# LoRA-A and gate columns joined to W, a reciprocal by exp(-ln), and down products held for the tail

## The chip, the cores and the metric

The kernel runs on the 8 cores of one Trainium2 chip. The cores exchange nothing: two cores share a sequence of 1024 tokens, and each makes 512 of them. The time is device microseconds (us) of the slowest core.

## The reference

Three layers follow one another on x of 4 x 1024 x 512. The first and the third are the same FFN with a mixture of LoRA experts, the second is attention-like with running sums. All is float32.

```python
def ffn(x):                          # x + 0.5 * ffn(layernorm(x)), first and last
    base = x @ W.T + b               # 512 -> 512
    logits = x @ gate_w.T + gate_b   # 8 experts
    top, idx = top_k(logits, 2); gates = softmax(top)
    xA = einsum('nd,erd->ner', x, lora_A)     # 8 experts of rank 16: 128 columns
    return base + sum over the two experts of gates * (xA @ lora_B)

def attn(x):                         # x + attn(layernorm(x)), between them
    q, k, v = split(rms(x) @ w_qkv.T); q = rms(q); k = rms(k)
    w = exp(k)
    y = sigmoid(q) * cumsum(w * v) / (cumsum(w) + 1e-6)      # along the 1024 tokens
    u, g = split(y @ w_swiglu.T)                             # 512 -> 2 x 2048
    return x + u * silu(g) @ w_out.T                         # 2048 -> 512
```

## The kernel before

**Tiles and products.** A core works on tiles of 128 tokens. Tiles 4 to 7 are its own 512 tokens (the body), tiles 0 to 3 the 512 tokens before them, which it needs for the running sums alone. A float32 product is made as three products of float32r parts: the names end in hh (high part of the tokens by high part of the weights), hl and lh. Each has four matmuls, one for every 128 rows of the 512 that are summed. Weights are split into `res_hi` and `res_lo` (ScalarE rounds, VectorE or GpSimd subtracts).

**Stage 1** makes the first FFN, then q, k, v, the running sums and y, for eight tiles. On every engine the order is written out by hand as words such as `Whh:5`, in `PE_STAGE1` to `SP_STAGE1` (lines 73 to 110); an engine takes them one after another and waits on semaphores. `T1` and `T2` are transposes of the normalised rows (line 423). `AGh` and `AGl` (lines 456 and 464) multiply them with the 128 columns of LoRA-A and the 8 of the gate: four matmuls of 272 columns (high and low weights side by side) and four of 136. `W..` are the products with W (line 437, 512 columns each). `choice` and `gating` (lines 840 to 881) pick two experts and scale the LoRA-A rows on VectorE, `TG` transposes them, `WBh` and `WBl` (lines 475 to 479) add LoRA-B to W's bank, and `x1` (line 929) adds the rows to x. `K..`, `V..`, `Q..` are the next products; `kexp` and `qexp` are exponentials on ScalarE; `TW`, `TWV`, `TE` transpose their results, `scanw` and `scanv` are the running sums on VectorE, each ended by a copy of the carry (line 890); `den` (line 958) makes the denominator, `recipa` and `recipb` (line 969) its reciprocal in two halves on VectorE, `ymul` the quotient, and `yhi`, `ylo` split it. The AG product of a tile has a PSUM bank of its own (`bank_o1` for most tiles) and waits only until the LoRA-A rows of the tile before have been gated; W's bank waits for `x1` of the tile before.

**Stage 2** goes over 16 blocks f of 128 hidden columns: a gate and an up product (`pe_hidden`, lines 417 to 419), tanh (line 782), two products on VectorE (lines 998 and 1004), the split into `h_hi` (line 668) and `h_lo` (line 804), and the down product of block f-1 into four banks, one for every body tile (`pe_down`). Blocks 0 to 9 take all 512 tokens at once. Blocks 10 to 15 go first over the front 256 tokens and then over the back 256 (`PASSES`, line 115), so that the last layer of tiles 4 and 5 can be made under the back passes (`PE_UNDER` and its like, lines 125 to 139). Gate and up of blocks 0 and 1 are begun at the end of stage 1 for the first three body tiles (`early_gate`, `early_up`: 384 columns a matmul) and ended with the last tile alone (128 columns) once its y is there. Weights of block f come in as 768 KB and are split by ScalarE and VectorE two blocks ahead (`act_record`, `dve_record`); block f waits for the staging place of block f-2.

**Stage 3**, the tail, is the last FFN for the four body tiles, in an order of its own (lines 140 to 149); the rows of each tile go out by one DMA behind `x3` (line 1035).

Of the kernel before, what the change touches and what calls it, by code (L numbers as in the profile page):

```python
# [19 lines left out]
F32 = mybir.dt.float32  # L20
# [5 lines left out]
P = 128  # L26
D = 512
# [18 lines left out]
O_AG = 0  # L46
O_W = O_AG + KT * AG
O_B = O_W + KT * D
# [7 lines left out]
PIECE_END = [O_W, O_W + HALF, O_B, O_K] + [O_K + (i + 1) * HALF for i in range((RES - O_K) // HALF)]  # L56
# [17 lines left out]
    "warm:0 warm:1 warm:2 warm:3 warm:4 T1:0 warm:5 warm:6 T1:1 warm:7 AGh:0 AGl:0 warm:8 Whha:0 AGh:1 AGl:1  "  # L74
    "Whhb:0 Wlha:0 Wlhb:0 Whh:1 TG:0 Wlh:1 Whla:0 Whlb:0 WBh:0 T1:2 WBl:0 TG:1 Whl:1 AGh:2 WBh:1 AGl:2 Whh:2  "
    "Whl:2 T1:3 WBl:1 T2:0 Wlh:2 Khha:0 Khhb:0 AGh:3 TG:2 Klha:0 Klhb:0 Whh:3 Khla:0 AGl:3 T1:4 Vhha:0 WBh:2  "
    "Whl:3 WBl:2 Wlh:3 T2:1 Khlb:0 Vhhb:0 Whh:4 Vlha:0 Vlhb:0 AGh:4 AGl:4 TG:3 Vhla:0 Vhlb:0 T2:2 Khh:1  "
    "WBh:3 Khl:1 Whl:4 Klh:1 Vhh:1 WBl:3 TG:4 Vhl:1 Vlh:1 T1:5 Wlh:4 WBh:4 Khh:2 Khl:2 Klh:2 WBl:4 Vhh:2  "
    "Vhl:2 T2:3 AGh:5 AGl:5 Vlh:2 T1:6 Khh:3 Vhh:3 Khl:3 Klh:3 T2:4 Vhl:3 Vlh:3 Whh:5 TG:5 Whl:5 Khh:4 Khl:4  "
    "Klh:4 Qhha:4 TPW:4 Qhhb:4 TPV:4 Qlha:4 Qlhb:4 Qhla:4 Qhlb:4 TW:4 Wlh:5 WBh:5 WBl:5 T1:7 AGh:6 AGl:6  "  # L80
    "Vhh:4 Vhl:4 T2:5 Vlh:4 Khh:5 Khl:5 TE:4 TWV:4 Klh:5 TG:6 Whh:6 Vhh:5 Whl:6 Wlh:6 TW:5 WBh:6 AGh:7 AGl:7  "
    "WBl:6 Vhl:5 Vlh:5 Whh:7 Whl:7 Qhh:5 Qhl:5 T2:6 TG:7 Wlh:7 WBh:7 Qlh:5 WBl:7 TWV:5 Khh:6 Khl:6 Klh:6  "
    "TE:5 Qhh:6 Qhl:6 T2:7 Qlh:6 Vhh:6 TW:6 Vhl:6 Vlh:6 TE:6 Qhh:7 Khh:7 Khl:7 Klh:7 TWV:6 Qhl:7 Qlh:7 Vhh:7  "
    "TW:7 Vhl:7 Vlh:7 TE:7 early_gate:0 TWV:7 early_up:0 early_gate:1 early_up:1")
DVE_STAGE1 = (
    "st1:0 st1:1 lo:0 T1lo:0 T1lo:1 lo:1 choice:0 gating:0 st1:2 choice:1 TGlo:0 gating:1 st1:3 T1lo:2 x1:0  "
    "st2:0 TGlo:1 choice:2 x1:1 gating:2 T2lo:0 T1lo:3 st1:4 st2:1 lo:5 TGlo:2 choice:3 gating:3 x1:2 st2:2  "
    "lo:7 T1lo:4 st1:5 T2lo:1 wv:0 choice:4 gating:4 TGlo:3 lo:9 TGlo:4 T2lo:2 st1:6 x1:3 st2:3 wv:1 T1lo:5  "
    "x1:4 st2:4 wv:2 T2lo:3 choice:5 T1lo:6 gating:5 T2lo:4 wv:3 TGlo:5 rla:0 st1:7 rlb:0 carry:4 scanw:4  "
    "x1:5 st2:5 choice:6 gating:6 T2lo:5 wv:4 rlc:0 den:4 rla:1 scanv:4 T1lo:7 TGlo:6 recipa:4 scanw:5 x1:6  "  # L90
    "st2:6 wv:5 choice:7 gating:7 rlb:1 rlc:1 TGlo:7 recipb:4 T2lo:6 x1:7 st2:7 scanv:5 den:5 recipa:5  "
    "recipb:5 T2lo:7 scanw:6 wv:6 den:6 recipa:6 recipb:6 scanv:6 ymul:6 scanw:7 wv:7 den:7 recipa:7 scanv:7  "
    "ymula:7 recipb:7 yloa:7 ymulb:7 ylob:7")
ACT_STAGE1 = (
    "norm1:0 hi:0 norm1:1 T1hi:0 T1hi:1 hi:1 hi:2 ex:0 hi:3 TGhi:0 ex:1 norm1:2 T1hi:2 TGhi:1 norm1:3 hi:4  "
    "norm2:0 ex:2 hi:5 T2hi:0 T1hi:3 TGhi:2 norm1:4 hi:6 ex:3 norm2:1 hi:7 T1hi:4 ksq:0 hi:8 T2hi:1 norm2:2  "
    "TGhi:3 kexp:0 hi:9 ex:4 T2hi:2 norm1:5 TGhi:4 ksq:1 kexp:1 T1hi:5 norm1:6 ksq:2 norm2:3 T2hi:3 kexp:2  "
    "norm2:4 rha:0 T1hi:6 rhb:0 ex:5 ksq:3 kexp:3 T2hi:4 TGhi:5 rhc:0 rha:1 norm1:7 ksq:4 kexp:4 rhb:1 qsq:4  "
    "skip:4 norm2:5 ex:6 T2hi:5 qexp:4 skip:5 T1hi:7 TGhi:6 ksq:5 kexp:5 rhc:1 ex:7 norm2:6 skip:6 TGhi:7  "
    "T2hi:6 qsq:5 qexp:5 yhi:4 ksq:6 norm2:7 kexp:6 T2hi:7 skip:7 qsq:6 qexp:6 yhi:5 ksq:7 kexp:7 qsq:7  "  # L100
    "yhi:6 qexp:7 yhia:7 yhib:7")
POOL_STAGE1 = (
    "rstd1:0 rstd1:1 lo:2 lo:3 bias:0 resid1:0 resid1:1 rstd1:2 resid1:2 rstd1:3 resid1:3 lo:4 rstd2:0  "
    "rstd2:1 lo:6 kscale:0 rstd1:4 rstd2:2 accw:0 lo:8 resid1:4 kscale:1 accv:0 accw:1 rstd1:5 accv:1  "
    "kscale:2 accw:2 accv:2 rstd1:6 rstd2:3 kscale:3 accw:3 rstd2:4 accv:3 skipab:4 kscale:4 resid1:5  "
    "qscale:4 rstd2:5 resid1:6 skipab:5 rstd1:7 resid1:7 kscale:5 rstd2:6 skipab:6 ymul:4 qscale:5 rstd2:7  "
    "skipab:7 kscale:6 ylo:4 qscale:6 ymul:5 ylo:5 kscale:7 qscale:7 ylo:6")
SP_STAGE1 = (
    "x:0 x:1 piece:0 piece:1 piece:2 gbias:0 x:2 piece:3 x:3 bias:0 piece:4 piece:5 piece:6 x:4 piece:7  "
    "piece:8 piece:9 x:5 x:6 rec:0 const:0 rec:1 x:7")  # L110


SPLIT_F = NF - PLACES
ALL, FRONT, BACK = slice(0, BODY), slice(0, BODY // 2), slice(BODY // 2, BODY)
PASSES = ([(f, ALL) for f in range(SPLIT_F)] + [(f, FRONT) for f in range(SPLIT_F, NF)]
          + [(f, BACK) for f in range(SPLIT_F, NF)])
BACK_FROM = NF

EARLY = 2
EARLY_TOKS, LATE_TOKS = slice(0, BODY - P), slice(BODY - P, BODY)  # L120
# [4 lines left out]
PE_UNDER = {17: "T:0",  # L125
            18: "T:1 AGh:0 AGl:0",
            19: "AGh:1 AGl:1",
            20: "TG:0",
            21: "Whh:0 TG:1"}
DVE_UNDER = {16: "x2:0 st:0 norm:0 x2:1",  # L130
            17: "Tlo:0 st:1 norm:1",
            18: "choice:0 Tlo:1",
            19: "choice:1 gating:0",
            20: "gating:1 TGlo:0"}
ACT_UNDER = {17: "Thi:0",
            18: "Thi:1 ex:0",
            19: "ex:1",
            20: "TGhi:0",
            21: "Thi:2"}
PE_TAIL = (  # L140
    "Whl:0 Wlh:0 WBh:0 WBl:0 T:2 Whh:1 Whh:2 T:3 AGh:2 AGl:2 Whh:3 AGh:3 Whl:1 AGl:3 Wlh:1 TG:2 Whl:2 WBh:1  "
    "Wlh:2 WBl:1 WBh:2 WBl:2 TG:3 Whl:3 Wlh:3 WBh:3 WBl:3")
DVE_TAIL = (
    "x2:2 st:2 x2:3 norm:2 st:3 norm:3 Tlo:2 x3:0 Tlo:3 choice:2 gating:2 choice:3 TGlo:1 gating:3 TGlo:2  "
    "x3:1 TGlo:3 x3:2 x3:3")
ACT_TAIL = (
    "Thi:3 ex:2 ex:3 TGhi:1 TGhi:2 TGhi:3")
POOL_TAIL = (
    "resid:0 rstd:0 rstd:1 resid:1 rstd:2 resid:2 resid:3 rstd:3")
# [12 lines left out]
def build_program(nc, x, resident, stream, bias, gate_bias, consts, out):  # L162
    with ExitStack() as ctx:
# [28 lines left out]
        x0 = [sb(f"x0_{i}", [P, D]) for i in range(4)]  # L192
# [3 lines left out]
        w_tok, wv_tok = sb("w_tok", [P, D]), sb("wv_tok", [P, D])  # L196
        w_acc, wv_acc = sb("w_acc", [P, D]), sb("wv_acc", [P, D])
# [6 lines left out]

        hid = sb("hid", [P, BODY])
        h_hi = [sb(f"h_hi{i}", [P, BODY], F32R) for i in range(2)]
        h_lo = [sb(f"h_lo{i}", [P, BODY], F32R) for i in range(2)]


        TAIL = range(3, 3 + TPC)  # L210
# [20 lines left out]
        ex = {k: sb(f"ex{k}", [P, 1]) for k in FFN}  # L231
        gden = {k: sb(f"gden{k}", [P, 1]) for k in FFN}
        grec = {k: sb(f"grec{k}", [P, 1]) for k in FFN}
        gated = {k: sb(f"gated{k}", [P, ER]) for k in FFN}
        gt_hi = {k: sb(f"gt_hi{k}", [P, P], F32R) for k in FFN}
        gt_lo = {k: sb(f"gt_lo{k}", [P, P], F32R) for k in FFN}

# [1026 lines left out]
```

## Time and profile before

| | us |
|---|---|
| median of 3 runs (277.78 to 278.33) | 278.2 |
| the profiled execution, its time | 277.7 |
| its span on the slowest core (first to last instruction) | 275.9 |
| spans of the eight cores | 275.0 to 275.9 |
| PE busy | 269.4 |
| VectorE (DVE), ScalarE (ACT), GpSimd (POOL) busy | 184.7, 106.0, 84.9 |

PE is TensorE's matmul. Its matmuls overlap: the duration of one is longer than the time from its start to that of the next, so a matmul's price is read as the distance of two starts, or from the chain of waits, which cuts the pieces where they touch. What lies between span and time (1.8 us) is outside of the program's instructions.

### The profile page before, as it was taken

The numbers are of one execution on the slowest core, as the hardware profiler recorded it, in microseconds if no ns is written. First come the engines' busy times: TensorE is split into PE (matmuls) and PEld (weight loads), VectorE is DVE, ScalarE is ACT, GpSimd is POOL, SyncE is SP. The second block draws the span as 40 slices with busy tenths as digits, with TensorE's granted clock in tenths as the row PEclk, the third lists the DMA queues.
The fourth block names the chain that finished last, engine by engine and source line by source line (L and its number), as shares of the span: only waits on it lengthen the run. The fifth ranks groups of instructions, "written<-read, shape, count | busy, mean of one in ns | idle before, by whom it ended". The sixth has DMA issues, their size and how long they took to land.

```text
span 275.9 us, 4283 instructions; the slowest of 8 cores (275.0 to 275.9 us)
## 1 busy us (share of the span) xinstructions
PE 269.4 (98%) x1468; PEld 229.3 (83%) x1468; DVE 184.7 (67%) x437; ACT 106.0 (38%) x208; POOL 84.9 (31%) x161
## 2 busy tenths in 40 slices
PE   8899999999999999999999999999999999999995
PEld 8778888887888877899888888888899999998883
DVE  2698978447989999997635544435547536764873
ACT  2665673544541462416423432423435412222110
POOL 5299789779470464400000000000000002400510
PEclk9999999999999999999999999999999999999999
DMA  6953704400030210003333212333134000000012
GB/s 162 283 208 114 223 8 125 142 0 4 0 114 0 72 46 1 2 0 114 116 114 115 86 42 103 114 116 114 48 146 148 3 2 0 0 2 0 0 42 114
DMA packets 5925, 21.00 MB, mean 76 GB/s; under 512 B 912, under 2 KB 912, under 8 KB 5904
## 3 DMA queue, kind: packets, MB, share of 16 engines
q1 hardware_dynamic: 5904, 20.73, 23.5%
q8 instruction: 12, 0.20, 0.3%
q14 instruction: 9, 0.07, 0.1%
HBM read 19.68 MB, written 1.05 MB: 75 GB/s over the span
## 4 chain that ended last, share of the span: by engine, by line
PE 65%; DVE 5%; POOL 4%; issue 2%; ACT 1%; POOLq 0%; DVEq 0%; ACTq 0%
PE bank_o L417 5%; PE bank_o L418 5%; PE bank_o L419 5%; PE bank_o L437 4%; PE bank_g L417 3%; PE bank_g L419 3%; PE bank_g L418 3%; PE bank_u L417 3%; PE bank_u L419 3%; PE bank_u L418 3%; PE side_a L419 2%; PE side_a L417 2%; PE side_a L418 2%; PE side_b L419 2%; PE side_b L417 2%
## 5 line engine op out<-in xcount | busy, mean ns | idle before, releaser
L1148 POOL TENSOR_TENSOR skip<-skip,half_bias 128x512 f32<-128x512 f32 x4 | 5.2, 1300 | 117.1 <-DVE body_tok L828 117.1
L804 DVE TENSOR_TENSOR res<-raw,res 128x512 fp32r<-128x512 f32 (+2 forms) x34 | 25.3, 772 | 3.7 <-ACT res L668 3.4
L668 ACT ACTIVATE h_hi<-hid 128x256 fp32r<-128x256 f32 (+1 forms) x22 | 11.3, 516 | 35.9 <-DVE hid L1004 35.9
L668 ACT ACTIVATE res<-raw 128x512 fp32r<-128x512 f32 (+2 forms) x36 | 23.4, 681 | 2.3 <-DMA raw<-resident 1.5
L437 PE MATMUL bank_o<-res,xt_hi 128*128 128x512 f32 x80 | 22.3, 406 | 0.0
L804 DVE TENSOR_TENSOR h_lo<-hid,h_hi 128x256 fp32r<-128x256 f32 (+1 forms) x22 | 12.9, 588 | 12.8 <-ACT h_hi L668 12.8
L998 DVE SCALAR_TENSOR_TENSOR hid<-hid,bank_g 128x256 f32<-128x256 f32 (+1 forms) x14 | 7.2, 515 | 18.0 <-ACT hid L782 18.0
L437 PE MATMUL side_b<-res,xt_hi 128*128 128x512 f32 x64 | 17.8, 402 | 0.0
L437 PE MATMUL bank_u<-res,xt_hi 128*128 128x512 f32 x64 | 17.3, 401 | 0.0
L437 PEld LDWEIGHTS bank_o<-res,xt_hi 128*128 128x128 f32 x80 | 14.1, 188 | 3.4 <-DVE x L929 0.3
L998 DVE SCALAR_TENSOR_TENSOR hid<-hid,side_a 128x512 f32<-128x512 f32 (+1 forms) x8 | 4.7, 587 | 17.4 <-ACT hid L782 17.3
L417 PE MATMUL bank_o<-res,h_hi 128*128 128x512 f32 x40 | 15.8, 395 | 0.0
L419 PE MATMUL bank_o<-res,h_lo 128*128 128x512 f32 x40 | 15.7, 393 | 0.0
L418 PE MATMUL bank_o<-res,h_hi 128*128 128x512 f32 x40 | 15.7, 392 | 0.0
L782 ACT ACTIVATE hid<-bank_g 128x256 f32<-128x256 f32 (+1 forms) x14 | 6.4, 460 | 23.5 <-PE bank_g L419 23.5
L703 ACT ACTIVATE norm<-x,mv 128x512 f32<-128x512 f32 x16 | 11.5, 718 | 8.6 <-DVE mv L824 8.6
L437 PEld LDWEIGHTS bank_u<-res,xt_hi 128*128 128x128 f32 x64 | 11.6, 188 | 2.7 <-issue 0.5
L437 PE MATMUL side_a<-res,xt_hi 128*128 128x512 f32 x48 | 13.4, 403 | 0.0
L437 PEld LDWEIGHTS side_b<-res,xt_hi 128*128 128x128 f32 x64 | 11.5, 189 | 2.2
L822 DVE BATCH_NORM_STATS2 bn<-x 128x6 f32<-128x512 f32 x16 | 11.0, 687 | 3.0 <-DMA x<-x_rows 2.7
L804 DVE TENSOR_TENSOR rec_lo<-raw,rec_hi 128x512 fp32r<-128x512 f32 x18 | 12.7, 730 | 0.3
L417 PE MATMUL bank_g<-y_hi,res 128*128 128x256 f32 (+1 forms) x36 | 11.6, 322 | 0.0
(283 smaller groups left out, 790.2 us busy)
## 6 DMA issues: line engine op xcount, KB each, us to landing
raw<-stream SPq DMA_DIRECT2D x16, 768.0 KB, 4.9
raw<-resident SPq DMA_DIRECT2D x5, 512.0 KB, 5.8
x<-x_rows SPq DMA_DIRECT2D x8, 256.0 KB, 4.1
skip<-resident SPq DMA_DIRECT2D x2, 512.0 KB, 6.4
out_rows<-skip SPq DMA_DIRECT2D x4, 256.0 KB, 2.0
body_tok<-resident SPq DMA_DIRECT2D x1, 512.0 KB, 4.2
raw<-resident SPq DMA_DIRECT2D x1, 272.0 KB, 5.3
body_tok<-resident SPq DMA_DIRECT2D x1, 256.0 KB, 9.4
```

Source lines behind the costliest of these rows:

```text
L417: pe.matmul(acc, st_hi, mv_hi, start=start, stop=False)
L418: pe.matmul(acc, st_hi, mv_lo, start=False, stop=False)
L419: return pe.matmul(acc, st_lo, mv_hi, start=False, stop=stop)
L437: last = pe.matmul(acc, part[:, kt * P:(kt + 1) * P], res[:, weight, o + kt * D:o + (kt + 1) * D], start=kind == "hh" and kt == 0, stop=st ...
L668: act.activation(dst, src, ACT.Copy).then_inc(S[ready], 1)
L703: act.activation(norm[k][:, :], rows, ACT.Identity, bias=mv_of[k][n % 2][:, 0:1], scale=-1.0).then_inc(S[f"norm{k}"], 1)
L782: act.activation(hid[:, toks], hidden_banks(p)[0][:, toks], ACT.Tanh, scale=0.5)\
L804: dve.tensor_tensor(lo, src, f32(hi), ALU.subtract).then_inc(S[ready], 1)
L822: o(dve.bn_stats(bn6[:, :], rows))
L998: dve.scalar_tensor_tensor(out=hid[:, toks], in0=hid[:, toks], scalar=1.0, in1=gate[:, toks], op0=ALU.add, op1=ALU.mult).then_inc(S["gate_ ...
L1148: pool.tensor_tensor(skip[t][:, :], skip[t][:, :], half_bias[:, :], ALU.add).then_inc(S["resid3"], 1)
```

## The change

For tiles 2 to 7 of stage 1 the eight AG matmuls and the twelve W matmuls become two sets of twelve: set A has LoRA-A, gate and the first 256 columns of W (392 columns a matmul), set B the other 256. The weights are laid out to suit (a block of 648 columns for every 128 rows). A and B fill a pair of neighbouring banks (pair 1 for tile 3, pair 0 for tiles 2 and 4 to 7), and a tile's first matmul waits for `x1` of the last tile in its pair (tiles 5 to 7: of the tile before). LoRA-B is added in two halves. Three VectorE operations of the choice fall away on these tiles, as the sum of the parts is now made in the bank.

The two halves of the VectorE reciprocal become a logarithm and an exponential on ScalarE and two operations of a Newton step on VectorE (in halves for the last tile). ScalarE loads a table with both functions at its start, and a second table, with tanh, ahead of stage 2.

All 16 blocks of stage 2 take 512 tokens. From block 10 on, only the down products of body tiles 0 and 1 follow at once; those of tiles 2 and 3, and all of blocks 14 and 15, are words `dn:` of the tail's order (`dn:60` is block 15, tile 0), put between the steps of the last FFN. The parts of h that wait for that have eight tiles, in the place of rows that stage 1 no longer needs. The early products of blocks 0 and 1 are now made for two body tiles, and the late ones for the other two (256 columns each). The last tile's W product, its `x3` and its output go in two halves of 256 columns. Every order list is new; SP now loads x:2 before the first half of W and the bias before LoRA-B (piece 3).

```diff
+AGW = AG + D
...
-            "Vhl:7 Vlh:7 TE:7 early_gate:0 TWV:7 early_up:0 early_gate:1 early_up:1")
+    "Khh:7 Vlh:6 Khl:7 Klh:7 TE:6 TWV:6 Qhh:7 Qhl:7 Qlh:7 TW:7 Vhh:7 Vhl:7 TE:7 Vlh:7 early_gate:0 TWV:7  "
+    "early_gate:1 early_up:0 early_up:1")
...
+    "wv:6 den:6 scanv:6 nt:6 scanw:7 ymul:6 den:7 wv:7 nta:7 scanv:7 ntb:7 ymula:7 ymulb:7 yloa:7 ylob:7  "
+    "rlc:1")
...
+    "rc:6 kexp:7 qsq:7 qexp:7 lna:7 rca:7 yhi:6 lnb:7 rcb:7 skip:7 rhc:1 yhia:7 yhib:7")
...
-EARLY_TOKS, LATE_TOKS = slice(0, BODY - P), slice(BODY - P, BODY)
+EARLY_TILES = (2, 2)
...
+    "dn:56 dn:57 dn:42 dn:60 dn:61 dn:46 dn:50 dn:54 T:0 dn:58 dn:62 dn:43 T:1 AGh:0 dn:47 dn:51 AGl:0 AGh:1  "
+    "Whh:0 AGl:1 T:2 dn:55 dn:59 dn:63 Whl:0 TG:0 Whh:1 Whh:2 AGh:2 T:3 AGl:2 Whl:1 Whl:2 AGh:3 TG:1 Xhh:0  "
...
+        pair = [ctx.enter_context(nc.psum_tensor(f"bank_pair{i}", [P, 1024], F32)) for i in range(2)]
...
+            elif name[0] in "AB" and name[1:] in KIND:
+                half, kind = "AB".index(name[0]), name[1:]
+                if kind == "hh":
+                    pe.wait_ge(S["x1_ready"], n - 1 if n <= PRE else n)
...
+                acc = w_pair(n)[:, 512:512 + W0] if half else w_pair(n)[:, 0:AG + W0]
...
+                    act.activation(near, rows, ACT.Ln).then_inc(S["ln_ready"], 1)
...
+                    act.activation(near, near, ACT.Exp, scale=-1.0).then_inc(S["guess_ready"], 1)
...
-                dve.reciprocal(rows, rows).then_inc(S["recip_ready"], 1)
+                dve.scalar_tensor_tensor(out=rows, in0=rows, scalar=-1.0, in1=near, op0=ALU.mult, op1=ALU.mult)\
+                    .then_inc(S["newton_order"], 1)
+                dve.wait_ge(S["newton_order"], i + 1)
+                dve.scalar_tensor_tensor(out=rows, in0=rows, scalar=2.0, in1=near, op0=ALU.add, op1=ALU.mult)\
+                    .then_inc(S["recip_ready"], 1)
...
+            act.preload_act_table_set("natural_log_exp_and_others")
             for name, n in fixed(ACT_STAGE1):
                 act_stage1(act, name, n)
+            act.preload_act_table_set("exp_and_others")
             act_stage2(act)
```

## Rows read from the trace of the kernel before

**Rows 1.** The page's busy time, share of the span and instructions of each engine

```profile
PE 269.4 (98%) x1468; PEld 229.3 (83%) x1468; DVE 184.7 (67%) x437; ACT 106.0 (38%) x208; POOL 84.9 (31%) x161
```

**Rows 2.** What PE waited for: total us, times, longest

```profile
PE side_b L423 <- ACT norm L703: 1.1, 1, 1.1
PE bank_o L423 <- ACT body_tok L756: 0.5, 1, 0.5
PE bank_o L423 <- POOL wv_acc L1126: 0.4, 1, 0.4
```

**Rows 3.** The chain of waits in stage 1: start, us, piece

```profile
70.34 0.93 PE bank_o L437 x4
...
71.96 0.44 PE bank_o L423 x4
72.40 0.51 PE bank_o L456 x4
72.91 0.40 PE bank_o L464 x4
```

**Rows 4.** PE in order of time, from TE:7 to the first down product

```profile
115.42 0.65 PE L423 MATMUL bank_o<-const,body_tok 128*128 128x128 f32 x4
116.00 0.41 PE L417 MATMUL bank_g<-y_hi,rec_hi 128*128 128x384 f32 x1
...
122.75 0.34 PE L417 MATMUL side_b<-y_hi,rec_hi 128*128 128x384 f32 x1
...
124.83 0.22 PE L417 MATMUL bank_g<-y_hi,rec_hi 128*128 128x128 f32 x1
...
130.14 0.45 PE L417 MATMUL bank_o<-rec_hi,h_hi 128*128 128x512 f32 x1
```

**Rows 5.** PE in order of time, a full pass and a half pass of stage 2

```profile
132.99 0.39 PE L417 MATMUL bank_g<-y_hi,res 128*128 128x512 f32 x1
...
138.56 0.39 PE L417 MATMUL bank_o<-rec_hi,h_hi 128*128 128x512 f32 x1
...
226.02 0.28 PE L417 MATMUL bank_g<-y_hi,res 128*128 128x256 f32 x1
...
228.79 0.39 PE L417 MATMUL bank_o<-res,h_hi 128*128 128x512 f32 x1
```

**Rows 6.** DVE in order of time, from den:7 to the first h_lo

```profile
116.62 0.68 DVE L958 SCALAR_TENSOR_TENSOR w_acc<-bank_o,body_tok 128x512 f32<-128x512 f32 x1
117.34 1.75 DVE L969 RECIPROCAL w_acc<-w_acc 128x256 f32<-128x256 f32 x1
...
121.08 1.74 DVE L969 RECIPROCAL w_acc<-w_acc 128x256 f32<-128x256 f32 x1
...
129.12 0.69 DVE L804 TENSOR_TENSOR h_lo<-hid,h_hi 128x512 fp32r<-128x512 f32 x1 [0.70 <-ACT h_hi L668]
```

**Rows 7.** ACT in order of time, end of stage 1, records, first tanh

```profile
123.47 0.42 ACT L668 ACTIVATE y_hi<-w_acc 128x256 fp32r<-128x256 f32 x1 [1.85 <-DVE w_acc L979]
123.79 1.66 ACT L668 ACTIVATE res<-raw 128x512 fp32r<-128x512 f32 x3
126.32 0.60 ACT L782 ACTIVATE hid<-bank_g 128x512 f32<-128x512 f32 x1 [0.87 <-PE bank_g L419]
```

**Rows 8.** Groups of ACT instructions by line and shape: busy us, mean ns

```profile
L747 ACT ACTIVATE w_tok<-bank_u,k_neg 128x512 f32<-128x512 f32 x8 | 5.5, 687 | 10.2 <-POOL k_neg L1114 10.2
...
L703 ACT ACT_TABLE_LOAD x1 | 1.3, 1283 | 0.7 <-PEq L1257 0.7
...
L668 ACT ACTIVATE y_hi<-w_acc 128x256 fp32r<-128x256 f32 x2 | 0.8, 418 | 7.7 <-DVE w_acc L979 7.7
```

**Rows 9.** Groups of DVE instructions by line and shape

```profile
L979 DVE TENSOR_TENSOR w_acc<-w_acc,body_tok 128x256 f32<-128x256 f32 x2 | 0.8, 418 | 0.0
```

**Rows 10.** The chain of waits, its end

```profile
272.46 0.25 PE bank_o L479
272.71 0.02 issue
272.73 0.75 DVE skip L1035
```

**Rows 11.** The page's DMA issues: count, KB each, us to landing

```profile
out_rows<-skip SPq DMA_DIRECT2D x4, 256.0 KB, 2.0
```

**Rows 12.** TW:4 on PE, x1:5 on DVE, in order of time

```profile
69.69 0.65 PE L423 MATMUL bank_o<-const,w_tok 128*128 128x128 f32 x4
...
72.29 0.75 DVE L929 SCALAR_TENSOR_TENSOR x<-bank_o,scale,x 128x512 f32<-128x512 f32 x1
```

## What it was predicted to do

> **What bounds the kernel now.** I read the page's busy time first [rows 1]: PE is at work for 269.4 of 275.9 us, no other engine for more than 67%. The waits come next, as a busy PE may still be one that is waited for. PE waits three times behind the warm-up [rows 2]: 1.1 us for the second tile's rows at the start, 0.5 us for qexp of tile 6, 0.4 us for GpSimd's sum of the prefix. So PE's own stream sets the end, and a part of the change is worth what it takes out of that stream, less the waits that it puts in. For prices I take distances of starts: 0.93 us for four matmuls of 512 columns (0.2325 each), 0.44 for a transpose of four, 0.51 for the four of 272, 0.40 for the four of 136 [rows 3]. That last number matters: 136 columns at the rate of the wide ones would take 0.062 us, and they take 0.100. Narrow matmuls meet a floor of some 0.11 us (a transpose of 128 columns: 0.44 / 4). The profile's execution took 277.7 us; the median of the runs shown is 278.2, so I make the sum against 277.7 and add 0.5 at the end.
>
> **The change part by part.**
>
> *Joined columns.* A tile's AG and W now take 0.51 + 0.40 + 3 x 0.93 = 3.70 us [rows 3]. After it, 12 matmuls of 256 columns cost what the half passes show, 24 in 228.79 - 226.02 = 2.77 us, 0.1154 each [rows 5], so 1.39. No row has 392 columns. The nearest have 384: the early products, 12 in 124.83 - 122.75 = 2.08 us, 0.1733 each [rows 4]; with 8/128 of the way to 0.2325 that is 0.177, and 12 make 2.12. Bounds are the rate of 512 columns alone (0.178) and 0.173. The tile takes 3.51: 0.19 saved, on six tiles **-1.1 us**. LoRA-B in six pieces of 0.1154 costs 0.69 against three of 0.2325, nothing. The three VectorE operations that fall away and the two-bank read of x1 lie beside PE's stream; they are worth nothing there unless VectorE is late, when they help.
>
> *Early and late products.* Before: four early groups from 116.00 to 124.83, less the TWV transposes among them (0.44), 8.39 us; four late ones of 128 columns from 124.83 to 130.14, 5.31 us, 0.1106 a matmul, at the floor [rows 4]. After: 96 of 256 columns, 96 x 0.1154 = 11.08. PE's work shrinks by 2.6 us. But the late products cover the chain from the last y to the first down product, and that one must be walked. Before, TE:7 starts at 115.42, den:7 at 116.62, yhib:7 (the last ScalarE step) ends at 123.89, so 7.27 us from den on [rows 4, 6, 7]. The two reciprocals go (1.7 each in the queue, 3.4) and two Newton halves come, each two operations of 0.36 to 0.42 [rows 9], together 1.65. The first half must wait for ln and exp on ScalarE, nearest rows 0.418 for a 256-column copy and 0.687 for a 512-column exp [rows 8]; two of 0.42 and the handing over are 1.0 us, of which wv:7 (0.66, before in front of den) now fills most. With wv and this gap I get 7.27 - 3.4 + 1.65 + 0.66 + 0.35 = 6.5, so yhib ends 1.2 + 6.5 = 7.7 us behind the start of TE:7. Behind it stands the second table load, 1.28 us [rows 8] where ScalarE had none, then the three records (1.66, 123.79 to 125.45), then from the start of tanh to the end of h_lo 129.81 - 126.32 = 3.49 [rows 6, 7]. Before, tanh waited 0.87 us for PE and the chain ended 0.3 us ahead of the first down product. Now that product can't start before 7.7 + 1.28 + 1.66 + 3.49 + 0.1 = 14.2 us. PE's own work in this stretch is TE 0.44, Vlh:7 0.93 (it is moved behind TE:7), early 5.54, TWV 0.44, late 5.54: 12.9. So PE stands for some 1.3 us, mostly in front of the first down product, and the stretch gains 130.14 - 115.42 = 14.72 less (14.2 - 0.93): **-1.4 us** of the 2.6. The table load has no cover; with the 0.9 us left of PE's late work it would have had some.
>
> The Trainium skill (ScalarE: Activation LUTs, What ACT_TABLE_LOAD costs) adds a drain of about 1.38 us to a load of 1.283 for every switch of set. The row has the load's 1283 ns; a drain shows nowhere, as the only load stands before ScalarE's first work. By the page the first down product would come 1.4 us later still.
>
> *Full passes.* A block costs 138.56 - 132.99 = 5.57 us in full and 2 x 2.77 = 5.54 in halves [rows 5]. Means over the passes may differ by a hundredth each way: **-0.1 us** for six blocks, bounds +0.2 and -0.5.
>
> *Stage 1's waits.* The body's reciprocals of tiles 4 to 6 (3.4 us each on VectorE) become 1.4 us there and two ScalarE steps of 0.6 to 0.7. VectorE loses some 6 us of work in the stretch that waited 0.5 us, plus the choice's operations. I walked the new orders with these durations: the prefix sums now reach GpSimd about 1 us before PE wants them (-0.4, with a start-up offset 0.5), TE:6 has 3 us more of cover (-0.5 to -0.7), and TE:7 waits about 0.3 us for qexp:7, since only TW and eight V matmuls (2.3 us) lie between Q's end and it, and qsq, GpSimd's scale and qexp take 2.6. Several other margins came out at 0.1 to 0.5 us, so I allow 0.5 for those that fail: **-0.4 us**, bounds -1.2 and +2. Start: x:2 and the bias go before weights on SP's queue, which delays W's first half and LoRA-B by under a microsecond each; PE has T1:2 and the AG products to fill it. Zero, bounds 0.5 each way.
>
> *The tail.* The 16 held down products (three matmuls, 0.70 us each, 11.1 together) only move. Three of them (2.1 us) stand between the last up product and dn:60, which needs h_lo of block 15: two VectorE steps of 0.69 and one ScalarE step of 0.63 behind up, 2.3 with the handing over. **+0.2 us**. Four (2.8) cover x2, statistics and norm of tile 0 (2.5), and so on; VectorE has 24 us of work to PE's 28, and my walk found no other wait. At the end x3 works on half a tile: 0.75 [rows 10] becomes 0.42 [rows 9], and its output has half of 256 KB, which took 2.0 us [rows 11]; I take 0.2 off that, bounds 0 and 0.5. **-0.5 us**.
>
> Sum: -1.1 - 1.4 - 0.1 - 0.4 + 0.2 - 0.5 = -3.3, so 274.4 for a like execution, and **274.9** beside the median.
>
> **The rivals.**
>
> *No stall at the first down product.* If ScalarE reaches the load early, or the chain behind y is shorter than walked, PE's work alone counts: another 1.3 us, 273.6. Against it: load and records stand in ScalarE's queue behind yhib, which is the chain itself.
>
> *The switch costs a drain.* The chain grows by 1.4 us, all of it uncovered: 276.3. For it: the page's rule. Against: every ScalarE operation before the load hands over by semaphore within 0.1 us of its end in these rows, so little is left to drain.
>
> *Stage 1 loses its margins.* Two or three of the thin margins fail by 0.7 us each: 276.5 to 277.2.
>
> *Slower: the pair of banks makes the body tiles a serial loop.* Before, a tile's AG waited only for the gating of the tile before; now A waits for x1 of that tile, and with it for the running sum that stands ahead of x1 on VectorE. TW:4 to x1:5 was 72.29 - 69.69 = 2.6 us, 3.4 to its end [rows 12]. In the new order 3.9 us of PE work lie between TW:5 and A of tile 7, 2.8 behind LoRA-B of tile 5, so the loop has about 0.5 us to spare at a turn. It decides if VectorE comes later than that: with one more running sum (1.8 us) ahead at each of three turns PE loses 3 x 1.3 = 3.9 and the gain is gone: 278.8. Against: VectorE gets lighter in just this stretch.
>
> *The joined columns give nothing*, because 24 weight loads in place of 20 set the pace: 276.0. Against: the half passes run 256 columns with a load each at 0.1154.
>
> **How the numbers follow.** Forecast 0.61 (own range 273.9 to 275.8), no stall 0.11, drain 0.09, margins 0.08, serial loop 0.07, nothing from joining 0.04. A run is told from no change at 0.2%, 0.55 us: faster is below 277.6. The forecast, no stall, drain and joining are faster, of the margins case most: 0.88; same 0.06; slower 0.06. The range leaves out the serial loop and the ends of the others: 273.2 to 276.8.
>
> **What would show it.** In the changed profile: A and B at 0.177 and 0.115 a matmul and no narrow AG; a late group of 1.4 us; ACT_TABLE_LOAD behind yhib, and PE waiting about 0.8 us for h_lo at the first down product, not for y; a wait of 0.3 us or less at dn:60; the last x3 at 0.42. I am wrong if PE waits for x1 ahead of A in tiles 5 to 7, or if more than 1 us of new waits stands in stage 1.

## The result and the profile after

The changed kernel took 275.56 us (median of 4 runs, 275.34 to 275.74) beside 278.08 (4 runs of the kernel before): a ratio of 0.9909, 95% interval 0.9894 to 0.9924. It is faster by 0.9%. Forecast were 274.9 us and a range of 273.2 to 276.8. Runs in which the cores of a whole die ran at a far lower clock are left out of every number here.

The first view to read is that of the cores. Each line has the span from the first to the last instruction and the mean granted clock of TensorE:

```profile
core 0: 271.9 us, clock 1.000
...
core 4: 273.8 us, clock 0.994
core 5: 272.5 us, clock 1.000
core 6: 273.6 us, clock 0.994
core 7: 271.9 us, clock 1.000
```

Six cores take 271.9 to 272.5 us at a full clock; cores 4 and 6 show 0.994 and take some 1.5 us more. Before, the cores took 275.0 to 275.9 at 0.998 to 1.000. The metric is the slowest core, so it pays for the two. In each of the four runs one or two cores were so, not always the same ones. The page's busy time, which answers [rows 1], shows PE 3.0 us lower and VectorE (DVE) 17 us lower:

```profile
PE 266.4 (97%) x1381; PEld 227.0 (83%) x1381; DVE 167.5 (61%) x404; ACT 109.8 (40%) x207; POOL 84.9 (31%) x161
```

What PE waited for on core 4, total, times and longest, answers [rows 2]:

```profile
PE side_b L463 <- ACT norm L818: 2.1, 1, 2.1
...
PE bank_o L457 <- DVE h_lo L930: 1.0, 2, 0.8
PE bank_pair L463 <- ACT body_tok L871: 0.3, 1, 0.3
```

The waits for GpSimd's sum and for qexp of tile 6 are gone. The first line is T1:1, and it has grown from 1.1 to 2.1 us; on the other cores it is now 0.9 to 1.7. The two waits for h_lo are the first down product (0.8) and dn:60; the last line is TE:7, waiting for qexp:7. The distance of the two starts around a wait, less that of two such matmuls without one, gives more than this view, and I use it below: 0.46 us at TE:7, 0.94 at the first down product (0.73 on core 0), 0.41 at dn:60.

Set A and set B of tile 6, PE in order of time on core 4:

```profile
88.34 1.59 PE L477 MATMUL bank_pair<-res,xt_hi 128*128 128x392 f32 x8
89.77 0.87 PE L477 MATMUL bank_pair<-res,xt_lo 128*128 128x392 f32 x4
90.48 0.64 PE L477 MATMUL bank_pair<-res,xt_hi 128*128 128x256 f32 x4
...
93.83 0.63 PE L477 MATMUL bank_pair<-res,xt_lo 128*128 128x256 f32 x4
94.30 0.28 PE L525 MATMUL bank_pair<-res,gt_hi 128*128 128x256 f32 x1
```

Four matmuls of 392 columns take 90.48 - 89.77 = 0.71 us, 0.1775 each (0.177 predicted), four of 256 take 94.30 - 93.83 = 0.47, 0.1175 each (0.1154). The stretch around the first down product on core 4, which answers [rows 4, 6, 7], first PE in order of time:

```profile
114.27 0.66 PE L463 MATMUL bank_pair<-const,body_tok 128*128 128x128 f32 x4 [0.30 <-ACT body_tok L871]
...
127.28 0.28 PE L459 MATMUL side_b<-y_hi,rec_lo 128*128 128x256 f32 x1
128.34 0.47 PE L457 MATMUL bank_o<-rec_hi,h_hi 128*128 128x512 f32 x1 [0.78 <-DVE h_lo L930]
```

Then ScalarE (ACT):

```profile
118.46 0.62 ACT L784 ACTIVATE rec_hi<-raw 128x512 fp32r<-128x512 f32 x1
120.85 0.76 ACT L784 ACTIVATE y_hi<-w_acc 128x256 fp32r<-128x256 f32 x2 [1.77 <-DVE w_acc L1135]
121.62 1.28 ACT L1355 ACT_TABLE_LOAD   x1
122.91 1.68 ACT L784 ACTIVATE res<-raw 128x512 fp32r<-128x512 f32 x3
124.50 0.58 ACT L908 ACTIVATE hid<-bank_g 128x512 f32<-128x512 f32 x1
```

And VectorE:

```profile
127.50 0.69 DVE L930 TENSOR_TENSOR h_lo<-hid,h_hi 128x512 fp32r<-128x512 f32 x1 [0.70 <-ACT h_hi L784]
```

TE:7 to the first down product takes 14.07 us (14.2 predicted) with Vlh:7 now in it; 14.72 before. The last y_hi ends 7.34 us behind TE:7 (7.7 predicted), the table load follows at once, then the records without a pause, then tanh, and PE waits for h_lo. Ahead of the table load ScalarE stands idle for 1.77 us. The end of the chain, which answers [rows 10], is now a half x3:

```profile
271.15 0.48 DVE L1201 SCALAR_TENSOR_TENSOR skip<-bank_pair,scale,skip 128x256 f32<-128x256 f32 x1 [1.28 <-PE bank_pair L780]
```

Where the time came from: the median core at a full clock went from 275.3 to 272.1 us, 3.2 less; core 0, step by step, from 275.0 to 271.9. Its TE:7 starts 2.05 us earlier (114.47 and 112.42), 0.93 of it because Vlh:7 now follows, so 1.1 net. TE:7 to the first down product is 0.65 shorter with Vlh:7 taken in (14.70 and 14.05), so 1.6 net. From there to the start of the last matmul it loses 0.36 (142.15 and 142.51), and the rest of the span gains 0.77 (0.67 on core 4).

Where the slow cores lose time is the start. A line has a stretch and its length, the busy time of PE, PEld, DVE, ACT and POOL, the granted clock, the DMA share and GB/s; first core 4:

```profile
9.30:12.00 2.70, 2.70 (x14) 2.61 (x13) 1.76 (x4) 2.24 (x5) 1.01 (x3) 0.50 0.94 271
```

The same stretch on core 5:

```profile
9.30:12.00 2.70, 2.61 (x23) 2.35 (x21) 1.87 (x5) 2.44 (x4) 1.00 (x3) 1.00 0.95 253
```

In the same 2.7 us core 4 has 14 matmuls at 1.2 GHz (0.50), core 5 has 23 at 2.4 GHz (1.00). By the trace's record of the clock it falls on core 4 at 9.27 us, 0.3 behind the end of PE's wait for T1:1, and is back 3.4 us later; on core 6 it falls at 8.64, 0.2 ahead of that wait's end, for as long. PE in order of time on core 4:

```profile
5.73 0.67 PE L463 MATMUL bank_o<-const,norm 128*128 128x128 f32 x4
6.24 0.61 PE L556 MATMUL bank_g<-w_acc 128*128 128x128 f32 x4
8.94 0.85 PE L463 MATMUL side_b<-const,norm 128*128 128x128 f32 x4 [2.10 <-ACT norm L818]
```

And its ScalarE:

```profile
7.62 0.66 ACT L784 ACTIVATE res<-raw 128x544 fp32r<-128x544 f32 x1 [2.49 <-DMA raw<-resident]
8.18 0.71 ACT L818 ACTIVATE norm<-x,mv 128x512 f32<-128x512 f32 x1
```

Between T1:0 and T1:1 the new order has one block of filling matmuls (four records, 0.44 us) where the old one had two. norm1:1, which T1:1 needs, is queued behind hi:0 (the first line), which waits for the first piece of weights. It was so before too, but hi:0 now starts later: at 7.62 us on core 4 after 6.99, at 6.90 on core 0 after 6.40. In the eleven profiles that have the new order of loads with this order on ScalarE, hi:0 starts at 6.7 to 7.3 us in the mean of the cores; in the one profile of before at 6.4. No run puts the order of loads back, so its part in the wait is not shown.

### The profile page after: what moved, and what is told of

Same layout as the page of the kernel before. It is cut to its first block, busy times and chain, and to the rows that moved or that the text cites. A ratio compares the mean times of both kernels' runs of the same rounds, so it can differ in the third digit from the quotient of the medians.

```text
span 273.8 us, 4105 instructions; the slowest of 8 cores (271.9 to 273.8 us)
## 1 busy us (share of the span) xinstructions
PE 266.4 (97%) x1381; PEld 227.0 (83%) x1381; DVE 167.5 (61%) x404; ACT 109.8 (40%) x207; POOL 84.9 (31%) x161
## 4 chain that ended last, share of the span: by engine, by line
PE 90%; DVE 3%; DMA 2%; ACT 2%; issue 1%; POOL 0%; SPq 0%; POOLq 0%; DVEq 0%
PE bank_pair L477 16%; PE bank_u L477 8%; PE side_b L477 7%; PE bank_pair L457 6%; PE bank_pair L459 6%; PE bank_pair L458 6%; PE bank_g L459 3%; PE bank_g L457 3%; PE bank_g L458 3%; PE side_b L459 2%; PE bank_u L457 2%; PE side_b L457 2%; PE bank_u L459 2%; PE side_b L458 2%; PE bank_u L458 2%; DMA raw<-resident 2%
## 5 line engine op out<-in xcount | busy, mean ns | idle before, releaser
L477 PE MATMUL bank_pair<-res,xt_hi 128*128 128x512 f32 (+2 forms) x160 | 34.5, 350 | 0.0
L477 PEld LDWEIGHTS bank_pair<-res,xt_hi 128*128 128x128 f32 x160 | 26.4, 188 | 3.0 <-DVE x L1081 0.2
L1154 DVE SCALAR_TENSOR_TENSOR hid<-hid,bank_pair 128x512 f32<-128x512 f32 x8 | 5.5, 688 | 21.9 <-ACT hid L908 21.9
L477 PE MATMUL bank_pair<-res,xt_lo 128*128 128x512 f32 (+2 forms) x80 | 18.3, 352 | 0.0
L784 ACT ACTIVATE h_hi<-hid 128x512 fp32r<-128x512 f32 x12 | 7.6, 634 | 24.7 <-DVE hid L1160 24.7
L1154 DVE SCALAR_TENSOR_TENSOR hid<-hid,bank_g 128x512 f32<-128x512 f32 x8 | 5.5, 687 | 19.6 <-ACT hid L908 19.6
L477 PEld LDWEIGHTS bank_pair<-res,xt_lo 128*128 128x128 f32 x80 | 13.4, 188 | 1.4
L930 DVE TENSOR_TENSOR h_lo<-hid,h_hi 128x512 fp32r<-128x512 f32 x12 | 8.3, 693 | 8.4 <-ACT h_hi L784 8.4
L784 ACT ACTIVATE xt_hi<-bank_g 128x512 fp32r<-128x512 f32 x13 | 7.7, 593 | 13.8 <-PE bank_g L463 13.0
L930 DVE TENSOR_TENSOR xt_lo<-bank_g,xt_hi 128x512 fp32r<-128x512 f32 x13 | 8.9, 682 | 4.5 <-ACT xt_hi L784 4.5
```

The costliest lines, as they stand in the source:

```text
L477: last = pe.matmul(acc, part[:, kt * P:(kt + 1) * P], res[:, weight, o + kt * step:o + kt * step + width], start=kind == "hh" and kt == 0, ...
L784: act.activation(dst, src, ACT.Copy).then_inc(S[ready], 1)
L930: dve.tensor_tensor(lo, src, f32(hi), ALU.subtract).then_inc(S[ready], 1)
L1154: dve.scalar_tensor_tensor(out=hid[:, :], in0=hid[:, :], scalar=1.0, in1=gate[:, :], op0=ALU.add, op1=ALU.mult).then_inc(S["gate_used"], 1)
```

## The experiments

The theory after this reading: joining and the Newton step give what the sum gave them; the table load stands uncovered; and the wait at T1:1 brings the fall of the clock for which the slowest core pays. The rivals stand in the expectations. All kernels are the changed one with the edit shown; of an order list the stretch that changes is shown. A run "with a fall" is one in which a core's mean clock is 0.994 or 0.988.

| kernel | runs without a fall, us | runs with a fall, us | ratio to before, 95% interval |
|---|---|---|---|
| changed, the runs of the result | none | 4: 275.34 to 275.74 | 0.9909, 0.9894 to 0.9924 |
| changed, again (e11_again) | 3: 274.18 to 274.59 | 3: 275.34 to 276.15 | 0.9897, 0.9876 to 0.9919 |
| e1_fill | 4: 274.33 to 274.85 | none | 0.9867, 0.9852 to 0.9882 |
| e2_gap | none | 6: 275.93 to 277.33 | 0.9947, 0.9930 to 0.9964 |
| e6_norm | 4: 274.48 to 274.81 | none | 0.9882, 0.9864 to 0.9901 |
| e3_table | none | 4: 274.45 to 274.65 | 0.9867, 0.9851 to 0.9882 |
| e4_recip | 4: 277.14 to 277.51 | 1: 278.31 | 0.9966, 0.9952 to 0.9979 |
| e5_split | 6: 277.16 to 277.46 | 3: 278.73 to 278.93 | 1.0003, 0.9985 to 1.0020 |
| e7_tail | 4: 273.86 to 274.63 | 2: 275.08, 275.66 | 0.9884, 0.9862 to 0.9907 |
| e9_tail2 | 4: 273.93 to 274.08 | 1: 275.43 | 0.9860, 0.9845 to 0.9874 |
| e8_best | 5: 273.18 to 273.73 | none | 0.9842, 0.9825 to 0.9858 |
| e10_best2 | 5: 273.10 to 273.71 | none | 0.9835, 0.9822 to 0.9848 |

### The start: e1_fill, e2_gap, e6_norm, e11_again

Three more blocks of filling matmuls ahead of T1:1; the one block there moved behind it; norm1:1 ahead of hi:0 on ScalarE; and the changed kernel itself.

```diff
# e1_fill
-T1:0 warm:5 T1:1 AGh:0
+T1:0 warm:5 warm:9 warm:10 warm:11 T1:1 AGh:0
# e2_gap
-T1:0 warm:5 T1:1 AGh:0 warm:6
+T1:0 T1:1 AGh:0 warm:5 warm:6
# e6_norm
-"norm1:0 hi:0 norm1:1 T1hi:0
+"norm1:0 norm1:1 hi:0 T1hi:0
```

> Three more blocks of filling matmuls (0.44 us each, 1.33 us in all) stand between T1:0 and T1:1, inside PE's wait of 1.81 us on core 0 and more on cores 4 and 6; nothing else changes. Theory: the fall of the granted clock to 0.5 on one or two cores (3.4 us long) follows PE's standing still before T1:1, and the slowest core pays about 1.5 us for it. Then all eight cores show a granted clock of 1.000 (as in the profile before the joining), T2:0 starts within 0.2 us of where it does on the undisturbed cores now (22.8 to 23.5 us), the eight spans lie within 0.8 us of each other at 271.9 to 272.6, and the time is 273.9 to 274.3 against 275.6 of the changed kernel. Rival 1: the fall has another cause than the standing still; then one or two cores still show 0.994 and spans near 273.7, and the time stays at 275.4 to 275.8. Rival 2: the filling delays T1:1; then the undisturbed cores grow by up to 0.5 us as well, and the time is 274.4 to 274.8.

> The one block of filling matmuls between T1:0 and T1:1 is put behind AGh:0, so that PE stands still 0.44 us longer there: 2.25 us on core 0 where it was 1.81. Nothing else changes, and T1:1 itself starts when it did. Theory (standing still brings the fall of the clock): more cores show the granted clock at 0.5 for 3.4 us, three to eight of them at 0.994, and T2:0 of those starts 1.5 us later; the slowest core stays near 273.8, so the time is 275.4 to 276.0, and the median of the eight spans rises from 272.2 to 273 or more. Rival (the fall has nothing to do with this wait): one or two cores as now, and the median of the spans 272.2 to 272.7.

> On ScalarE norm1:1 goes ahead of hi:0, which waits for the first piece of weights until about 6.9 us; nothing else changes. Theory: T1:1 is late because norm1:1 is queued behind hi:0. norm1:1 then starts as soon as its statistics are there, at 5.6 to 6.4 in place of 7.5, T1:1 starts at 6.4 to 7.2 in place of 8.2, AGh:0 at 8.0 to 8.5 in place of 8.8, no core shows the granted clock at 0.5 in the start, T2:0 starts up to 0.6 us earlier, and the time is 273.3 to 274.2. Rival: the wait only moves from T1:1 to AGh:0, which needs the piece; PE then stands still 1.5 us or more there, one or two cores still show 0.994, and the time stays at 275.2 to 275.8.

> The changed kernel itself, beside the two others of this group. The same start stood in e3_table, e4_recip, e5_split and e7_tail, and there the fall of the granted clock came in all runs, in one of five, in three of nine and in two of six. Theory (the fall comes by chance of the moment when PE stands still 1.8 to 2.1 us before T1:1): a run with one or two cores at 0.994 takes 275.3 to 275.8 us, one without takes 273.9 to 274.7, and both kinds are seen. Rival (it belongs to the one chip): all runs alike.

With the filling no core's clock fell in four runs, and the spans of the profiled one are 271.9 to 272.5. The time, 274.44 us, is above the 273.9 to 274.3 of the theory and within the 274.4 to 274.8 of the second rival, by which the filling itself delays T1:1. For that rival: on five of the eight cores PE no longer waits for T1:1, so the filling sets its start, and over the four runs the cores' median span is 272.3 us, where those of the changed kernel at a full clock have 271.95. Against it: e3_table and e8_best, which adds the filling (and e7's tail, which gave nothing), both have 271.2. Whether the filling costs the undisturbed cores anything stays open. Where a wait at T1:1 is left, it is 0.2 to 0.5 us; on core 1:

```profile
PE side_b L463 <- ACT norm L818: 0.5, 1, 0.5
```

With the gap made longer the clock fell in all six runs, on two to six cores each; in the profiled one on all but cores 2 and 6:

```profile
core 0: 274.5 us, clock 0.994
core 1: 274.2 us, clock 0.994
core 2: 272.0 us, clock 1.000
...
core 7: 274.1 us, clock 0.994
```

PE in order of time on core 7:

```profile
8.64 0.66 PE L463 MATMUL side_b<-const,norm 128*128 128x128 f32 x4 [2.05 <-ACT norm L818]
```

Its time, 276.78 us, is above the 275.4 to 276.0 that was expected. In three of the six runs one core shows 0.988 and takes 275.1 to 275.5 us; in the others the slowest core, at 0.994, takes 274.1 to 274.7. Why a core falls to 0.988 is not shown, as no run with one was profiled. The rival that the fall has nothing to do with this wait is out: the work is the same in e2_gap, only its place differs.

e6_norm answers in another way. norm1:1 does start earlier, but less so than expected: at 6.28 to 6.89 us on the eight cores (5.6 to 6.4 expected), and T1:1 at 7.05 to 7.67 (6.4 to 7.2). What norm1:1 waits for now is T1:0, on core 4:

```profile
6.89 0.72 ACT L818 ACTIVATE norm<-x,mv 128x512 f32<-128x512 f32 x1 [1.83 <-PE bank_o L463]
```

The rest goes in part with the rival: AGh:0, which needs the piece, waits in turn, 0.69 to 0.91 us. It starts at 8.41 to 9.02 us, where it was 8.80 to 9.63 in the changed kernel's first profile and 8.05 to 9.56 in e11_again. PE on core 4:

```profile
7.67 0.66 PE L463 MATMUL side_b<-const,norm 128*128 128x128 f32 x4 [0.40 <-ACT norm L818]
9.02 0.74 PE L501 MATMUL bank_pair<-res,xt_hi 128*128 128x272 f32 x4 [0.69 <-DVE res L930]
```

No core's clock fell in four runs all the same, and the time is 274.56, not the 273.3 to 274.2 expected. The changed kernel takes 274.18 to 274.59 without a fall, so nothing was gained of the idle time itself; it stands in two parts with T1:1 between them in place of one, and the clock stayed.

Over all kernels with the start of the change unaltered (the changed one twice, e3, e4, e5, e7, e9) the fall came in 18 of 39 runs; with e1's or e6's start in none of 18; with e2's in 6 of 6. e11_again has both kinds on one chip: three runs with 275.34 to 276.15, three without, 274.18 to 274.59. That it belongs to one chip is out, though the four runs of the result all had it. In the profiles of the seven runs with the start unaltered (56 cores) the clock fell on six cores, whose wait for T1:1 was 1.4 to 2.3 us; on twelve others the wait was 1.4 to 2.2 and the clock stayed, and none of the 38 with a shorter wait lost it. So in these profiles the fall came with long waits alone, and what picks the cores among those that have one stays open.

### The parts: e3_table, e4_recip, e5_split

The second table load ahead of yhia:7; VectorE's reciprocal in place of Ln, Exp and Newton, with which the second table load goes too; the 392 columns taken apart in 11 of each tile's 12 matmuls. Lines left out are marked by dots.

```diff
# e3_table
             for name, n in fixed(ACT_STAGE1):
+                if name == "yhia":
+                    act.preload_act_table_set("exp_and_others")
                 act_stage1(act, name, n)
-            act.preload_act_table_set("exp_and_others")
# e4_recip
-            act.preload_act_table_set("natural_log_exp_and_others")
+            act.preload_act_table_set("exp_and_others")
...
-            act.preload_act_table_set("exp_and_others")
...
+                dve.reciprocal(rows, rows).then_inc(S["recip_ready"], 1)
# e5_split
-                last = pe_product(pe, 1, n, acc, AG + W0 if half else 0, kind, stop=final, step=AGW,
-                                  width=W0 if half else AG + W0)
...
+                    rest = range(len(whole), KT)
+                    pe_product(pe, 1, n, acc[:, AG:AG + W0], AG, kind, rest, step=AGW, width=W0)
+                    last = pe_product(pe, 1, n, acc[:, 0:AG], 0, kind, rest, stop=final, step=AGW, width=AG)
```

> The switch of ScalarE's tables (1.28 us, now behind the last y_hi and ahead of the first records) is moved ahead of yhia:7, where ScalarE stands idle 1.77 us. Theory: the load is what makes h_lo late for the first down product; records and tanh then start 1.28 us earlier, PE's wait there (0.73 us on core 0, 0.94 on core 4) goes to under 0.1, TE:7 to first down shrinks from 14.05 to about 13.3, and the time falls by 0.7 to 0.95 us, to 274.6 to 274.9. Rival 1 (a switch also costs a drain beside its 1.28 us): yhia starts later, the last y_lo too, and PE gets a wait ahead of the late halves of the first passes; then the gain is under 0.4 us. Rival 2 (the chain is bound by VectorE or by the gate product, not by ScalarE): PE's wait at the first down product keeps 0.4 us or more.

> The reciprocal goes back to VectorE's own (one of 512 columns a tile, two of 256 for the last), in the places of the Newton steps; Ln, Exp and the second table go. It prices the reciprocal part alone, with the joined matmuls kept. In the rows of the kernel before, a half of 256 columns took 1.75 us where two Newton operations of 0.42 stand now, so VectorE is busy some 8.4 us more (4 tiles x 2.1), of which 1.8 lie on the path from TE:7 to the last y_hi; the table load of 1.28 us goes from ScalarE, of which 0.7 to 0.9 were paid. Theory: the last y_hi ends 1.5 to 2.5 us later after TE:7 (8.8 to 9.8 against 7.33), TE:7 itself starts up to 1 us later by VectorE's queue, and the time is 276.2 to 278.0. Rival 1 (the gain came from joining and from the order of the work, the Newton step adds little): 275.2 to 276.0. Rival 2 (without the switch it is faster): 274.6 to 275.2.

> In the joined tiles the 392-column matmuls are taken apart again into one of 256 and one of 136 columns: 11 of the 12 of each tile (the very first stays whole), so that the same columns go through in 66 more instructions; nothing else changes. Theory (joining pays because a matmul of 136 columns costs as much time as one of twice its columns): 0.117 + 0.109 stand in place of 0.177, so 0.05 us more for each, 0.54 a tile, 3.2 us over the six tiles; some of it falls where PE waits anyway (0.46 ahead of TE:7). TE:7 starts 2.7 to 3.3 us later on an undisturbed core (112.4 now), and the time is 278.0 to 279.0 against 275.6. Rival (only the columns cost time, 0.45 ns each): 136 columns then add 0.061, nothing is lost, and the time stays at 275.3 to 275.9.

**e3_table** did what the theory said. ScalarE in order of time on core 4:

```profile
117.31 1.28 ACT L1355 ACT_TABLE_LOAD   x1
119.06 0.76 ACT L784 ACTIVATE y_hi<-w_acc 128x256 fp32r<-128x256 f32 x2 [0.47 <-DVE w_acc L1135]
119.72 1.66 ACT L784 ACTIVATE res<-raw 128x512 fp32r<-128x512 f32 x3
```

And PE:

```profile
125.70 0.28 PE L459 MATMUL side_b<-y_hi,rec_lo 128*128 128x256 f32 x1
125.81 0.39 PE L457 MATMUL bank_o<-rec_hi,h_hi 128*128 128x512 f32 x1
```

The load lies in the idle time, 0.47 us of which is left; the records follow y_hi at once; the first down product follows the last late product without a wait, 13.31 us behind TE:7 (112.50) where it was 14.07. Over the four runs the cores at a full clock have a median of 271.2 us, 0.75 under the 271.95 of the changed kernel's four; the time, 274.57, still holds the fall in all four runs.

**e4_recip**: with VectorE's reciprocals in the new order it takes 277.14 to 277.51 without a fall, 3.1 us more than the changed kernel without one (274.24, the middle of three). On core 0 the last y_hi ends 9.74 us behind TE:7, in the interval that was expected, and PE waits in new places, total, times and longest:

```profile
PE bank_g L457 <- DVE y_lo L930: 1.4, 1, 1.4
...
PE bank_pair L514 <- DVE gated L1026: 1.1, 1, 1.1
PE bank_o L463 <- DVE wv_tok L1096: 0.7, 1, 0.7
```

The first is the late products waiting for y_lo, the third TWV:7. The second is TG:7 (1.3 by starts): a reciprocal of 3.34 us, tile 4's, stands ahead of the choice and gating of tile 7 on VectorE. TE:7 starts 1.7 us later on core 0 (114.08 after 112.42), where up to 1 was expected. So Ln, Exp and the Newton step, less the table load that they bring, are worth 3.1 us in this order, 1.3 of it ahead of TE:7 by the wait at TG:7 and some 1.7 behind it (15.74 us to the first down product after 14.05). The rival that they add little is out.

**e5_split**: the same columns in 66 more instructions cost 3.1 us (277.16 to 277.46 without a fall; the 278.0 to 279.0 that was expected held the fall, and runs with one take 278.73 to 278.93). The price of the narrow matmul gave 3.2, the price by columns nothing. TE:7 starts 3.4 us later on core 0 (115.82). The groups of PE's instructions on core 0 (busy us, mean ns) show why such a view doesn't tell it: 136 columns are shown with 261 ns, since each record overlaps the next.

```profile
L477 PE MATMUL bank_pair<-res,xt_hi 128*128 128x256 f32 x90 | 14.8, 287 | 0.0
L477 PE MATMUL bank_pair<-res,xt_hi 128*128 128x136 f32 x42 | 6.1, 261 | 0.0
```

It isn't the form of before, where four of a tile's AG matmuls had 272 columns: that took 3.70 us a tile [rows 3], the joined one takes 12 x 0.1775 + 12 x 0.1175 = 3.54.

### The tail: e7_tail, e9_tail2

```diff
# e7_tail
-dn:42 dn:60 dn:61 dn:46 dn:50 dn:54 T:0 dn:58 dn:62
+dn:42 dn:46 dn:60 dn:61 dn:50 dn:54 T:0 dn:58 dn:62
# e9_tail2
-dn:42 dn:60 dn:61 dn:46 dn:50 dn:54 T:0 dn:58 dn:62
+dn:42 dn:46 dn:60 dn:61 dn:50 dn:54 dn:58 T:0 dn:62
```

> In the tail dn:46 goes ahead of dn:60, so that three held down products stand in front of the first one that needs h_lo(15), not two. Theory: PE's wait there (0.41 us) goes, and no other takes its place, since T:0 stands 2.1 us or more behind dn:60 and did not wait at all when it stood 2.8 us behind: 0.3 to 0.45 us off the stretch from the first down product to the last matmul, and the time is 275.1 to 275.3 (with one or two cores at a clock of 0.994 as now). Rival: x2, its statistics and its norm take longer than 2.1 us after dn:60 and 61, so T:0 or T:1 waits in its place, and the stretch shrinks by less than 0.15.

> As e7_tail (dn:46 ahead of dn:60), and dn:58 goes ahead of T:0 besides, so that T:0 stands 2.8 us behind dn:60 again, as in the changed kernel. Theory: neither dn:60 nor T:0 waits (0.41 and 0.49 us before), no other wait takes their place, and the stretch from the first down product to T:3 shrinks from 130.2 to 129.7 to 129.9 us; the time is 0.3 to 0.45 us under that of e11_again, compared run with run of the same number of cores at 0.994. Rival: T:1, AGh:0 or T:2, which now stand closer behind T:0, wait in their place; the stretch stays at 130.1 or more.

In e7_tail dn:60 doesn't wait any more, but T:0 does, as the rival said. PE on core 1:

```profile
242.96 0.39 PE L459 MATMUL bank_pair<-rec_hi,h_late 128*128 128x512 f32 x1
243.68 0.63 PE L463 MATMUL bank_pair<-const,body_tok 128*128 128x128 f32 x4 [0.33 <-DVE body_tok L953]
```

T:0 starts 0.72 us behind the last matmul where the next start would be 0.23: 0.49 in place of 0.41, and from the first down product to T:3 it takes 130.2 us as before the edit. The time without a fall, 273.86 to 274.63, is that of the changed kernel too (274.18 to 274.59). In e9_tail2 both waits are gone, but T:1 and AGh:0 then start 0.1 us late each, and the stretch shrinks to 129.96: 0.2 us, between theory and rival. Runs without a fall take 273.99 (median) against 274.24.

### Together: e8_best, e10_best2

The edits of e1_fill and e3_table, with e7's tail in the first and e9's in the second.

> The filling of e1_fill, the earlier table load of e3_table and the order of e7_tail together. If the three act in separate places, as the theory says: 1.2 us (start) + 1.0 (table) + 0.35 (tail) off 275.6, so 273.0 to 273.4, all cores at a granted clock of 1.000, spans of 270.5 to 271.5. Rival (they share a limit, for instance the records' DMA behind the first passes takes the place of the table load): 273.6 to 274.4.

> The filling of e1_fill, the earlier table load of e3_table and the tail of e9_tail2. If the tail's wait goes without another: 0.35 to 0.5 us under e8_best (273.55), so 273.0 to 273.3, spans of 270.2 to 271.2, and all cores at a granted clock of 1.000. Rival (a wait takes its place): 273.4 to 273.7.

e8_best took 273.55 us, a little above the 273.0 to 273.4 expected, as e7's tail gave nothing; the five runs of e10_best2 have a median of 273.31, at the edge of the 273.0 to 273.3 of the theory. The intervals of the two ratios overlap, so these times do not tell them apart. Both kernels are at a full clock on every core, and faster than the one before (by 1.6%) and the changed one. PE waits on core 1 of e10_best2, all of them:

```profile
PE bank_g L556 <- POOL w_acc L1332: 1.3, 1, 1.3
PE bank_pair L463 <- ACT body_tok L871: 0.3, 1, 0.3
```

The first is the very start, the other TE:7, which is left. Of the other cores three still wait for T1:1, the longest 1.0 us (core 4), at a full clock.

## Why the prediction came out as it did

The time was in the range, 0.66 us above the forecast. By its own steps:

- **Joined columns, -1.1**: held. The measured prices (0.1775 and 0.1175 us) make -1.0, and e5_split shows that it is the narrow matmul that is saved, not columns. The rival that weight loads take the gain is out.
- **Stretch to the first down product, -1.4**: -1.6 on core 0, but two terms in it were mis-sized. PE stands 0.73 us on core 0 and 0.94 on core 4 ahead of the first down product, where some 1.3 was reckoned, since PE's own work in the stretch is 13.3 us (its length in e3_table, which has no such wait) and not 12.9. The chain sets the end, as walked, and e3_table shows that the table load makes the wait. The last y_hi came 0.4 us earlier than reckoned, and the way from there to the down product took 6.7 us for 6.5. The rival without a stall fell as predicted, by the load in ScalarE's queue; moving the load gives 0.74 us, not the 1.3 of its price.
- **The switch with a drain**: the load takes 1.28 us, starts 0.01 us behind the end of y_hi, and the records start 0.01 us behind it; in e3_table y_hi waits for VectorE behind the load and ends as early as before. The Trainium skill (ScalarE: Activation LUTs, What ACT_TABLE_LOAD costs) adds a drain of about 1.38 us to the load at every switch of set. It shows in neither place, and the measurement decides.
- **Stage 1's waits, -0.4**: by starts on core 0 the old waits of 0.55 (GpSimd's sum) and 0.68 (TE:6) went and TE:7's 0.46 came, 0.8 net, more than the step had. But the step for the start ("Zero, bounds 0.5 each way") failed. PE loses 1.0 us there on core 0: 0.8 at T1:1 (1.81 after 1.02) and 0.26 at T1:2. I looked at the delay of W's first half and of LoRA-B by SP's queue alone, and didn't count the fillers between T1:0 and T1:1, nor that norm1:1 stands behind hi:0 on ScalarE, so that a later first piece of weights delays T1:1. Of the 0.8 us the filler that is gone makes 0.44, and the rest comes with hi:0, 0.5 us later on core 0. With the joined columns all this makes 0.8 us net at TE:7, where 1.1 were measured; 0.3 is in no piece. The text's own sign of error, over 1 us of new waits in stage 1, is there.
- **The start's second price** was in no case at all: the longer wait let the clock fall on one or two cores, and the slowest core sets the time. That is 1.1 us in e11_again between the medians of runs with and without it (275.37 and 274.24), more than the whole distance from the forecast.
- **Full passes -0.1, dn:60 +0.2**: +0.36 measured on core 0, of which 0.41 is the wait; right in place, twice the size: the chain to h_lo(15) took 2.5 us behind the last up product where 2.3 was reckoned.
- **End of the tail, -0.5**: -0.77 on core 0, -0.67 on core 4. x3's half measured 0.48 where 0.42 was taken.
- **The serial loop** (slower): no wait for x1 ahead of A in any tile; VectorE was early enough. e4_recip is near its condition, a later VectorE, and there the wait came for the gating instead.

The undisturbed cores gained 3.2 us where 3.3 were predicted, and part of that agreement is chance: the start's miss was made up by the other waits, the stretch and the end.

## What to carry to other kernels

When a new order changes what stands in front of an early wait, count on each core what PE does between its start and that wait: a metric of the slowest of eight cores pays for a clock that falls on one of them. Look for a table load's place in the idle time ahead of the last step that the chain needs, not behind it. A down product moved to cover one wait takes the cover from another, so walk both.

## What was not expected of the hardware

The granted clock fell from 2.4 to 1.2 GHz within the first 10 us on single cores around the end of a wait of PE of 1.4 to 2.4 us (e2_gap among them; it fell between 0.5 us ahead of that end and 1.1 behind it). It came back after 3.4 us, and cost such a core about 1.5 us. Not each core with such a wait fell, so the same program has runs of 274.2 and of 276.2 us on one chip. Two waits of 0.40 and 0.69 us on core 4 of e6_norm, with a transpose between them, did not bring it. The table load in the middle of ScalarE's work took its 1.28 us, with 0.01 us on either side of it.
